# Sparse expert blocks: the next block's rows turned before the third up-projection, and copied before the third activation

## Chip, cores and metric

One NeuronCore of one Trainium2 chip. The metric is the device time of one launch of the whole program in microseconds (us); the time before is the median of three runs. The profile is of one execution of the same program, taken by the hardware profiler.

## What is computed

A small network of four pairs, each a mixing layer and a feed-forward layer, over 8192 tokens (8 images of 32x32) of 64 channels, in float32. The change lies in the feed-forward layers of the last two pairs ("ffn2" and "ffn3"), mixtures of eight experts of which each token uses two:

```python
logits = flat @ router_w.T
topk_probs, topk_idx = jax.lax.top_k(jax.nn.softmax(logits, -1), 2)
topk_probs = topk_probs / (topk_probs.sum(-1, keepdims=True) + 1e-9)
h = jax.nn.silu(einsum('nc,ehc->neh', flat, w1)) * einsum('nc,ehc->neh', flat, w3)   # hidden width 682
y = einsum('neh,ech->nec', h, w2)
out = einsum('ne,nec->nc', gates, y)                                                 # gates: topk_probs, else 0
```

## The kernel before, in words

The program runs eight stages one after the other (a mixing and a feed-forward stage for each pair), with a barrier between them. `sparse_stage` (line 825) is called twice, for "ffn2" and "ffn3", and each time computes only the two chosen experts of each token. Its first part normalizes, routes, and stores each token's row twice (once for each chosen expert) into a table `slots` in HBM, sorted by expert. GpSimd (POOL) issues these row stores, `store_row` at line 892, as indirect DMAs of one tile each: those of the first quarter of the tiles (32 stores) before the block loop, those of the second quarter (32) and of the last half (64) while the blocks already run. A stage then walks over 71 blocks of 256 rows, each with one expert. The blocks come in three phases, which begin at blocks 0, 9 and 25: a phase's rows are there once its row stores have landed.

Five queues run through the 71 blocks at once, each in its own program order, tied by semaphores.

**SyncE (SP)**, line 1211. For each block b: `load_weights(b)` (line 1235, 544 KB, four buffers; it waits until the downs of block b-4 are done) and then `load_x(b)` (line 1228, 66 KB, 26 buffers; it waits at blocks 9 and 25 for the row stores of the phase, at line 1224, and from block 26 on for the output stores of block b-26). The queue is in order: what waits at its head holds up all loads behind it.

**TensorE (PE)**, line 1270. For each block b, in this order:

```python
pe.wait_ge(x_copied, b + 1)                          # 1332
pe.wait_ge(w_loaded[b % WEIGHTS], ...)
up(b, 0); downs(b - 1, 0, 2)
up(b, 1); downs(b - 1, 2, BESIDE)
up(b, 2)                                             # 1340
turn_x(b + 1)                                        # 1342
turn_back(b - 2)                                     # 1344
```

`up(b, c)` (line 1295, 16 matmul instructions) makes part c of the hidden layer for both up-projections, in two PSUM buffers used in turn; so the n-th up waits until the product of n-2 has been taken (`hidden_done`). `downs` (lines 1310 and 1316) add the down-projection of the block before. `turn_x(b+1)` (line 1279, 16 instructions) transposes the next block's rows by products with an identity into columns 0 to 127 of two PSUM banks, `turn_ps`. `turn_back(b-2)` (line 1326, 8 instructions) transposes the output of two blocks ago into columns 128 to 191 of the same two banks. All of these use the array in quarters of 64x64.

**ScalarE (ACT)**, line 1349. For each block: the SiLU of parts 0 and 1 (line 1374), `keep_first(b-1)` (line 1363, first half of the down sums, after the downs are done), the SiLU of part 2, and `copy_x(b+1)` (line 1355): the turned rows from `turn_ps` to SBUF, which `up(b+1, 0)` reads. `copy_x(b+1)` waits for `turn_x(b+1)` and, so that two engines never use a bank at once, for `turn_back(b-2)`.

**VectorE (DVE)**, line 1380. For each block: the products of parts 0 and 1 (line 1407, SiLU times the other up-projection), `keep_y(b-1)` (line 1384), the product of part 2, and `gate(b-2)` (line 1393), which reads the output turned back from `turn_ps` and scales it by its gate. `gate(b-2)` waits for `turn_back(b-2)` and, because it reads the same banks, for `copy_x(b+1)` (line 1390). In the first eight blocks VectorE also makes the tables of the later phases.

**GpSimd (POOL)**, line 1256. After its row stores, for each block: two indirect stores of the gated output (line 1265).

After block 70 the results are read back and added to the tokens (line 1422).

Of the kernel before, what the change touches and what calls it, by code (L numbers as in the profile page):

```python
# [774 lines left out]
SLOT_BLOCKS = ALL_SLOTS  # L775
# [49 lines left out]
def sparse_stage(nc, sem, k, name):  # L825
    dram = k.dram
    blocks_of_rows = k.slots.rearrange("(b p j) c -> b p j c", p=P, j=SUB)
    with ExitStack() as ctx:
# [344 lines left out]
        with ExitStack() as inner:  # L1173
# [3 lines left out]
            def psi(n):  # L1177
# [15 lines left out]
            x_turned, x_copied, up_done, silu_done, hidden_done = (  # L1193
                sem(f"{name}_{n}") for n in ("x_turned2", "x_copied", "up_done", "silu_done", "hidden_done"))
            down_done, y_first, y_kept, turned_back, y_ready = (
                sem(f"{name}_{n}") for n in ("down_done", "y_first", "y_kept", "turned_back", "y_ready"))
# [73 lines left out]
            @block.tensor  # L1270
            def _(pe):
                def turn_x(b):
                    pe.wait_ge(x_loaded[b % HELD], 16 * (b // HELD + 1))
                    if b >= 4:
                        pe.wait_ge(y_ready, b - 3)
                    for j in range(SUB):
                        for t, tokens in enumerate(halves_of):
                            for copy in halves_of:
                                last = nc.tensor.matmul(turn_ps[copy, t, j * CH:(j + 1) * CH], xin[tokens, b % HELD, j, 0:CH],  # L1279
                                                        k.ident[tokens, tokens], start=True, stop=True)  # L1280
                    last.then_inc(x_turned, 1)

                def up(b, c):
                    n = UPS * b + c
                    if n >= 2:
                        pe.wait_ge(hidden_done, n - 1)
                    first, end = PARTS_OF_HIDDEN[c]
                    for at in range(first, end, BLOCK):
                        for w, inputs in enumerate(halves_of):
                            for side, out in enumerate(halves_of):  # L1290
                                whole = at < BESIDE * BLOCK
                                square = at // BLOCK * 2 + side if whole else SQUARES - 1
                                tokens = slice(0, BLOCK) if whole else slice(side * P, (side + 1) * P)
                                width = BLOCK if whole else P
                                last = nc.tensor.matmul(up_ps[w][n % 2][out, at - first:at - first + width],  # L1295
                                                        weights[inputs, b % WEIGHTS, square * CH:(square + 1) * CH],
                                                        turned[inputs, b % 2, tokens], start=True, stop=True)
                    last.then_inc(up_done, 1)

                def downs(b, first, end):  # L1300
                    if first == 0 and b >= 1:
                        pe.wait_ge(y_kept, b)
                    for s in range(first, end):
                        if s % 2 == 0:
                            pe.wait_ge(hidden_done, UPS * b + s // 2 + 1)
                        col = UP_COLS + s * CH
                        for r, inputs in enumerate(halves_of):
                            for j, out in enumerate(halves_of):
                                at = s * BLOCK + j * P
                                nc.tensor.matmul(y_ps[r][out, 0:P], weights[inputs, b % WEIGHTS, col:col + CH],  # L1310
                                                 hidden[inputs, b % 2, at:at + P], start=(s == 0),
                                                 stop=(s == BESIDE - 1 and r != j))
                    if end == BESIDE:
                        col, at = UP_COLS + BESIDE * CH, BESIDE * BLOCK
                        for r, rows in enumerate(halves_of):
                            last = nc.tensor.matmul(y_ps[r][rows, 0:P], weights[rows, b % WEIGHTS, col:col + CH],  # L1316
                                                    hidden[rows, b % 2, at:at + P], start=False, stop=True)
                        last.then_inc(down_done, 1)

                def turn_back(b):  # L1320
                    pe.wait_ge(y_kept, b + 1)
                    if b >= 1:
                        pe.wait_ge(y_ready, b)
                    for j, inputs in enumerate(halves_of):
                        for t, tokens in enumerate(halves_of):
                            last = nc.tensor.matmul(turn_ps[tokens, j, OUT], y_half[inputs, b % 2, tokens],  # L1326
                                                    k.ident[inputs, inputs], start=True, stop=True)
                    last.then_inc(turned_back, 1)

                turn_x(0)  # L1330
                for b in range(SLOT_BLOCKS):
                    pe.wait_ge(x_copied, b + 1)
                    pe.wait_ge(w_loaded[b % WEIGHTS], 16 * (b // WEIGHTS + 1))
                    up(b, 0)
                    if b >= 1:
                        downs(b - 1, 0, 2)
                    up(b, 1)
                    if b >= 1:
                        downs(b - 1, 2, BESIDE)
                    up(b, 2)  # L1340
                    if b + 1 < SLOT_BLOCKS:
                        turn_x(b + 1)
                    if b >= 2:
                        turn_back(b - 2)
                downs(SLOT_BLOCKS - 1, 0, BESIDE)
                turn_back(SLOT_BLOCKS - 2)
                turn_back(SLOT_BLOCKS - 1)

            @block.scalar
            def _(act):  # L1350
                def copy_x(b):
                    act.wait_ge(x_turned, b + 1)
                    if b >= 3:
                        act.wait_ge(turned_back, b - 2)
                    nc.scalar.copy(turned[:, b % 2, :].rearrange("p (j t i) -> p t j i", j=SUB, t=2),  # L1355
                                   turn_ps[:, :, 0:P].rearrange("p t (j i) -> p t j i", j=SUB))\
                        .then_inc(x_copied, 1)

                def keep_first(b):
                    act.wait_ge(down_done, b + 1)  # L1360
                    if b >= 2:
                        act.wait_ge(turned_back, b - 1)
                    nc.scalar.copy(y_half[:, b % 2, :], y_ps[0][:, 0:P]).then_inc(y_first, 1)

                copy_x(0)
                for b in range(SLOT_BLOCKS):
                    for c, (first, end) in enumerate(PARTS_OF_HIDDEN):
                        n = UPS * b + c
                        if c == 2 and b >= 1:
                            keep_first(b - 1)  # L1370
                        act.wait_ge(up_done, n + 1)
                        if n >= 2:
                            act.wait_ge(hidden_done, n - 1)
                        nc.scalar.activation(silu[:, n % 2, 0:end - first], up_ps[0][n % 2][:, 0:end - first],  # L1374
                                             ACT.Silu).then_inc(silu_done, 1)
                    if b + 1 < SLOT_BLOCKS:
                        copy_x(b + 1)
                keep_first(SLOT_BLOCKS - 1)

            @block.vector  # L1380
            def _(dve):
# [4 lines left out]

                def gate(b):
                    dve.wait_ge(turned_back, b + 1)
                    if b + 3 < SLOT_BLOCKS:
                        dve.wait_ge(x_copied, b + 4)  # L1390
                    if b >= HELD:
                        dve.wait_ge(y_stored[b % HELD], 2 * 16 * (b // HELD))
                    nc.vector.tensor_tensor(yout[:, b % HELD, :, :], turn_ps[:, :, OUT],  # L1393
                                            xin[:, b % HELD, :, CH].unsqueeze(2).to_broadcast([P, SUB, CH]),
                                            ALU.mult).then_inc(y_ready, 1)
# [3 lines left out]
                for b in range(SLOT_BLOCKS):  # L1399
# [11 lines left out]
                    if b < 8:  # L1411
                        (count_blocks, take_blocks, table_experts, table_places)[b % 4](ch, 1 + b // 4)
                keep_y(SLOT_BLOCKS - 1)
                gate(SLOT_BLOCKS - 2)
                gate(SLOT_BLOCKS - 1)
                n = 0

# [1911 lines left out]
```

## Time and profile before

| what | us |
|---|---|
| median of three runs | 2196.26 (2189.0 to 2198.67) |
| profiled execution: its time | 2183.37 |
| its span (first to last instruction) | 2181.5 |
| first block of ffn2 starts, last one starts | 1225.43, 1568.24 |
| first block of ffn3 starts, last one starts | 1800.06, 2142.66 |
| busy over the span: PE, DVE, ACT, POOL | 1492.4, 1199.8, 946.8, 595.5 |

A block starts where TensorE begins `up(b, 0)`. TensorE's granted clock is 1.00 (2.4 GHz) through the blocks but for the first microseconds of each stage, where it is 0.50 (1.2 GHz). "PE" rows are matmuls, "PEld" rows are the weight loads that go with them; "SPq" rows are the issues of DMAs.

### The profile page before, as it was taken

To read this page: it belongs to the slowest core of one execution; us is meant where nothing else is said; L and a number is where in the kernel's file an instruction comes from. 1 tells how busy PE (TensorE), PEld (TensorE's weight loads), DVE (VectorE), ACT (ScalarE), POOL (GpSimd) and SP (SyncE) were. 2 spreads that over 40 slices of the span, in tenths; PEclk is the share of its full clock that TensorE was granted. 3 is DMA by queue.
4 is the path that set the end of the run, shared out by engine and by line. 5 is a ranking of instruction groups with operands and counts; after the bars stand their busy time and mean duration, and the time that the engine had idled before them with its cause. 6 is when DMAs were issued, how large, how long until landed. Compare 5 with 4: busy or idle time off the path is not lost. (4 is left out here: it accounts for less than half of the span.)

```text
span 2181.5 us, 55530 instructions
## 1 busy us (share of the span) xinstructions
PE 1492.4 (68%) x23457; PEld 974.7 (45%) x23457; DVE 1199.8 (55%) x2418; ACT 946.8 (43%) x1715; POOL 595.5 (27%) x591
## 2 busy tenths in 40 slices
PE   2799996897899960302304588888746538888883
PEld 2433333345333340100103477777636437777773
DVE  5753336655633357488887554444462456444444
ACT  2566663333666633325124244444323424444441
POOL 0100000001000000000004777754443077777442
PEclk8899997996999965555555799999968759999997
DMA  1322210001232200000000455444367115555444
GB/s 42 80 63 78 75 53 21 1 1 42 72 87 69 78 14 0 0 0 0 0 0 25 127 156 156 155 154 150 98 157 156 24 57 163 157 156 157 152 144 149
DMA packets 109209, 178.38 MB, mean 82 GB/s; under 512 B 38074, under 2 KB 66490, under 8 KB 108450
## 3 DMA queue, kind: packets, MB, share of 16 engines
q1 hardware_dynamic: 91682, 156.85, 25.6%
q0 software_dynamic: 17280, 17.99, 2.5%
q8 instruction: 186, 3.05, 0.6%
q14 instruction: 61, 0.50, 0.1%
HBM read 150.06 MB, written 24.70 MB: 80 GB/s over the span
## 5 line engine op out<-in xcount | busy, mean ns | idle before, releaser
L1295 PE MATMUL ffn_up_ps<-ffn_turned,ffn_weights 64*64 64x256 f32 (+1 forms) x6816 | 454.4, 368 | 90.1 <-ACT ffn_turned L1355 86.0
L1407 DVE TENSOR_TENSOR ffn_hidden<-ffn_silu,ffn_up_ps 128x512 f32<-128x512 f32 (+1 forms) x426 | 274.0, 643 | 365.5 <-ACT ffn_silu L1374 352.7
L892 POOL DMA_INDIRECT slots<-ffn_rows,ffn_slot x256 | 255.8, 999 | 533.1 <-DVE ffn_slot L1005 386.0
L1374 ACT ACTIVATE ffn_silu<-ffn_up_ps 128x512 f32<-128x512 f32 (+1 forms) x426 | 239.4, 562 | 334.1 <-PE ffn_up_ps L1295 334.1
L746 ACT ACTIVATE ffn_hidden<-ffn_up_ps,ffn_b 128x512 f32<-128x512 f32 x512 | 310.3, 689 | 156.5 <-PE ffn_up_ps L638 156.4
L1295 PEld LDWEIGHTS ffn_up_ps<-ffn_turned,ffn_weights 64*64 64x64 f32 x6816 | 262.6, 134 | 154.4 <-ACT ffn_turned L1355 105.3
L1265 POOL DMA_INDIRECT results<-ffn_yout,ffn_xin x284 | 271.9, 957 | 209.0 <-DVE ffn_yout L1393 139.8
L638 PE MATMUL ffn_up_ps<-ffn_T,ffn_up_w 64*64 64x512 f32 x2048 | 253.7, 598 | 6.2 <-ACT ffn_hidden L746 6.2
L662 PE MATMUL ffn_y_ps<-ffn_hidden,ffn_down 64*64 64x512 f32 x2048 | 251.0, 601 | 6.2 <-DVE ffn_gated L530 5.8
L1310 PE MATMUL ffn_y_ps<-ffn_hidden,ffn_weights 64*64 64x128 f32 x5680 | 206.2, 269 | 0.0
L1310 PEld LDWEIGHTS ffn_y_ps<-ffn_hidden,ffn_weights 64*64 64x64 f32 x5680 | 179.5, 133 | 35.9 <-DVE ffn_hidden L1407 0.4
L530 DVE SCALAR_TENSOR_TENSOR ffn_gated<-ffn_y_ps,ffn_b,ffn_gates 128x512 f32<-128x512 f32 x112 | 79.5, 746 | 172.7 <-PE ffn_y_ps L662 172.7
L638 PEld LDWEIGHTS ffn_up_ps<-ffn_T,ffn_up_w 64*64 64x64 f32 x2048 | 91.6, 134 | 140.4 <-issue 87.6
L662 PEld LDWEIGHTS ffn_y_ps<-ffn_hidden,ffn_down 64*64 64x64 f32 x2048 | 82.3, 134 | 150.0 <-issue 94.8
L1279 PE MATMUL ffn_turned_ps<-ident,ffn_xin 64*64 64x64 f32 x2272 | 81.3, 226 | 31.4 <-DMA ffn_xin<-slots 31.4
L1279 PEld LDWEIGHTS ffn_turned_ps<-ident,ffn_xin 64*64 64x64 f32 x2272 | 69.1, 134 | 33.7 <-DMA ffn_xin<-slots 33.6
L539 DVE TENSOR_TENSOR ffn_y_total<-ffn_y_total,ffn_gated 128x512 f32<-128x512 f32 x112 | 77.0, 688 | 5.6
L1077 PE MATMUL ffn_turn_ps<-ident,D 128*128 128x128 f32 x64 | 17.1, 430 | 89.2 <-DVE D L944 89.2
L2197 PE MATMUL dc_conv_ps<-dc_fresh,dc_step_w 128*128 128x512 f32 x144 | 67.6, 617 | 8.8 <-DVE dc_fresh L2183 8.8
L2783 POOL MEMSET hyp_ones<- 128x128 f32 x1 | 0.2, 204 | 268.7 <-POOLq L3155 268.7
L1355 ACT COPY ffn_turned<-ffn_turned_ps 128x256 f32<-128x256 f32 x142 | 52.9, 372 | 44.5 <-PE ffn_turned_ps L1279 39.5
L2022 POOL MEMSET dc_first<- 128x128 f32 x1 | 0.2, 204 | 256.2 <-POOLq L3155 256.2
(415 smaller groups left out, 2081.7 us busy)
## 6 DMA issues: line engine op xcount, KB each, us to landing
ffn_weights<-in_ffn_weights SPq DMA_DIRECT2D x142, 544.0 KB
ffn_gates<-gate_rows SPq DMA_DIRECT2D x128, 256.0 KB
ffn_xin<-slots SPq DMA_DIRECT2D x142, 66.0 KB
sht_mix<-in_sht_weights SPq DMA_DIRECT2D x8, 1024.0 KB, 8.4
results<-ffn_yout,ffn_xin POOLq DMA_INDIRECT x284, 2.7
slots<-ffn_rows,ffn_slot POOLq DMA_INDIRECT x256
D<-results SPq DMA_DIRECT2D x16, 256.0 KB, 5.6
ffn_second<-results SPq DMA_DIRECT2D x16, 256.0 KB, 6.2
```

The costliest lines, as they stand in the source:

```text
L530: nc.vector.scalar_tensor_tensor(target, y_ps[half][:, :], b2[:, e:e + 1], gates[:, n % GATES, half, :], ALU.add, ALU.mult).then_inc(y_gat ...
L539: nc.vector.tensor_tensor(total[:, :], total[:, :], gated[:, half, :], ALU.add)\
L638: last = nc.tensor.matmul(up_ps[j][out, :], up_w[tokens, 2 * p + half, square * CH:(square + 1) * CH], T[tokens, g * NTOK:(g + 1) * NTOK], ...
L662: last = nc.tensor.matmul(y_ps[half][out, :], down[inputs, p, square, :], hidden[inputs, n % 2 * UNITS + square % 2 * 2 + th, :], start=(s ...
L746: nc.scalar.activation(hidden[:, n % 2 * UNITS + j, :], up_ps[j][:, :], ACT.Gelu, bias=b1[:, bias_at:bias_at + 1], scale=1.0).then_inc(hid ...
L892: nc.gpsimd.indirect_dma_start(k.slots, bass.IndirectOffsetOnAxis(slot[c][:, tile:tile + 1], 0), rows[c][:, tile, :], None).then_inc(row_s ...
L1265: nc.gpsimd.indirect_dma_start(k.results, bass.IndirectOffsetOnAxis(xin[:, b % HELD, j, CH + 1:CH + 2].bitcast(I32), 0), yout[:, b % HELD, ...
L1279: last = nc.tensor.matmul(turn_ps[copy, t, j * CH:(j + 1) * CH], xin[tokens, b % HELD, j, 0:CH], k.ident[tokens, tokens], start=True, stop ...
L1295: last = nc.tensor.matmul(up_ps[w][n % 2][out, at - first:at - first + width], weights[inputs, b % WEIGHTS, square * CH:(square + 1) * CH] ...
L1310: nc.tensor.matmul(y_ps[r][out, 0:P], weights[inputs, b % WEIGHTS, col:col + CH], hidden[inputs, b % 2, at:at + P], start=(s == 0), stop=( ...
L1374: nc.scalar.activation(silu[:, n % 2, 0:end - first], up_ps[0][n % 2][:, 0:end - first], ACT.Silu).then_inc(silu_done, 1)
L1407: nc.vector.tensor_tensor(hidden[:, b % 2, first:end], silu[:, n % 2, 0:end - first], up_ps[1][n % 2][:, 0:end - first], ALU.mult).then_in ...
```

## The change

TensorE turns the next block's rows before the third up instead of after it. ScalarE copies them between `keep_first` and the third SiLU instead of behind the third SiLU. The banks of `turn_ps` are kept apart in another way: the copy no longer waits for `turn_back`, but `turn_back` waits for the copy, and `gate` no longer waits for the copy (it waits for `turn_back`, which now comes after it).

```diff
 def turn_back(b):
     pe.wait_ge(y_kept, b + 1)
     if b >= 1:
         pe.wait_ge(y_ready, b)
+    pe.wait_ge(x_copied, min(b + 4, SLOT_BLOCKS))
...
     up(b, 1)
     if b >= 1:
         downs(b - 1, 2, BESIDE)
-    up(b, 2)
     if b + 1 < SLOT_BLOCKS:
         turn_x(b + 1)
+    up(b, 2)
     if b >= 2:
         turn_back(b - 2)
...
 def copy_x(b):
     act.wait_ge(x_turned, b + 1)
-    if b >= 3:
-        act.wait_ge(turned_back, b - 2)
...
-    if c == 2 and b >= 1:
-        keep_first(b - 1)
+    if c == 2:
+        if b >= 1:
+            keep_first(b - 1)
+        if b + 1 < SLOT_BLOCKS:
+            copy_x(b + 1)
     act.wait_ge(up_done, n + 1)
...
-    if b + 1 < SLOT_BLOCKS:
-        copy_x(b + 1)
...
 def gate(b):
     dve.wait_ge(turned_back, b + 1)
-    if b + 3 < SLOT_BLOCKS:
-        dve.wait_ge(x_copied, b + 4)
```

## Rows read from the trace of the kernel before

**Rows 1.** The page's costliest groups: line 1295, busy and mean ns, then idle before it

```profile
L1295 PE MATMUL ffn_up_ps<-ffn_turned,ffn_weights 64*64 64x256 f32 (+1 forms) x6816 | 454.4, 368 | 90.1 <-ACT ffn_turned L1355 86.0
...
L1295 PEld LDWEIGHTS ffn_up_ps<-ffn_turned,ffn_weights 64*64 64x64 f32 x6816 | 262.6, 134 | 154.4 <-ACT ffn_turned L1355 105.3
```

**Rows 2.** The chain that ended last, end of a late block of ffn3: start, us, what

```profile
2088.91 0.36 ACT ffn_silu L1374
...
2089.31 0.38 ACT ffn_turned L1355
```

**Rows 3.** The timeline of that block, and of the next one's start: start, us, engine

```profile
2084.92 1.09 PE L1295 MATMUL ffn_up_ps<-ffn_turned,ffn_weights 64*64 64x256 f32 x16 [0.55 <-ACT ffn_turned L1355]
...
2088.23 0.27 ACT L1363 COPY ffn_y_half<-ffn_y_ps 128x128 f32<-128x128 f32 x1 [0.25 <-PE ffn_y_ps L1316]
...
2088.50 0.41 PEld L1279 LDWEIGHTS ffn_turned_ps<-ident,ffn_xin 64*64 64x64 f32 x13
...
2088.57 0.27 PE L1295 MATMUL ffn_up_ps<-ffn_turned,ffn_weights 64*64 64x128 f32 x1
...
2088.87 0.75 SPq L1228 DMA_DIRECT2D ffn_xin<-slots  x1
...
2089.43 0.55 DVE L1407 TENSOR_TENSOR ffn_hidden<-ffn_silu,ffn_up_ps 128x384 f32<-128x384 f32 x1 [0.53 <-ACT ffn_silu L1374]
2089.73 0.64 PEld L1295 LDWEIGHTS ffn_up_ps<-ffn_turned,ffn_weights 64*64 64x64 f32 x16 [0.68 <-ACT ffn_turned L1355]
...
2090.98 0.69 PEld L1295 LDWEIGHTS ffn_up_ps<-ffn_turned,ffn_weights 64*64 64x64 f32 x16
```

**Rows 4.** Line 1355, who waited for it from block 25 on, ffn2 (1349 to 1569)

```profile
  PEld ffn_up_ps L1295: 33.6, 46
  PE ffn_up_ps L1295: 27.3, 46
```

**Rows 5.** The same of ffn3 (1922.5 to 2143.5): us in total, times

```profile
  PEld ffn_up_ps L1295: 34.7, 46
  PE ffn_up_ps L1295: 28.4, 46
```

**Rows 6.** Timeline, ffn3's last row store, and the load of block 25's rows in both stages

```profile
1914.15 0.96 POOL L892 DMA_INDIRECT slots<-ffn_rows,ffn_slot  x1 [0.30 <-issue]
...
1917.80 0.33 SPq L1228 DMA_DIRECT2D ffn_xin<-slots  x1
...
1343.99 0.33 SPq L1228 DMA_DIRECT2D ffn_xin<-slots  x1
```

**Rows 7.** Timeline of PE: block 25's rows turned, blocks 26 and 70 start, in both stages

```profile
1348.17 0.22 PE L1279 MATMUL ffn_turned_ps<-ident,ffn_xin 64*64 64x64 f32 x2
...
1354.55 1.09 PE L1295 MATMUL ffn_up_ps<-ffn_turned,ffn_weights 64*64 64x256 f32 x16 [0.71 <-ACT ffn_turned L1355]
...
1568.24 1.09 PE L1295 MATMUL ffn_up_ps<-ffn_turned,ffn_weights 64*64 64x256 f32 x16 [0.55 <-ACT ffn_turned L1355]
...
1921.67 0.22 PE L1279 MATMUL ffn_turned_ps<-ident,ffn_xin 64*64 64x64 f32 x2
...
1927.92 1.09 PE L1295 MATMUL ffn_up_ps<-ffn_turned,ffn_weights 64*64 64x256 f32 x16 [0.67 <-ACT ffn_turned L1355]
...
2142.66 1.09 PE L1295 MATMUL ffn_up_ps<-ffn_turned,ffn_weights 64*64 64x256 f32 x16 [0.55 <-ACT ffn_turned L1355]
```

**Rows 8.** Timeline, ffn3's first load of rows and their turn

```profile
1795.03 0.36 SPq L1228 DMA_DIRECT2D ffn_xin<-slots  x1
...
1797.20 0.71 PE L1279 MATMUL ffn_turned_ps<-ident,ffn_xin 64*64 64x64 f32 x16 [15.62 <-DMA ffn_xin<-slots]
```

**Rows 9.** Busy time by stretch: us, PE, PEld, DVE, ACT, POOL, PEclk, DMA share, GB/s

```profile
1578.00:1580.00 2.00, 0.00 (x0) 0.00 (x0) 0.00 (x0) 0.00 (x0) 1.49 (x2) 0.70 0.05 16
...
1803.00:1805.00 2.00, 1.85 (x40) 0.98 (x32) 0.98 (x2) 0.86 (x2) 1.69 (x2) 0.73 0.82 309
```

**Rows 10.** The chain that ended last, ffn3's first weights from issue to landing

```profile
1795.57 4.36 DMA ffn_weights<-in_ffn_weights
```

## Prediction

> **What bounds the kernel now.** I read the page's costliest groups first. The third ups, second ups and first ups of all blocks share line 1295, and before it TensorE stands idle for 86.0 us, its weight loads for 105.3 us, in both cases until line 1355, ScalarE's copy of the turned rows, has ended [rows 1]. No other wait of the block loops comes near that. The chain of waits then says where in a block this lies: third SiLU, copy, first up of the next block, with nothing between them [rows 2]. The timeline of one block puts times to it [rows 3]. From the start of its first up (2084.92) the third up ends at 3.92 (2088.57 + 0.27); the turns that follow on TensorE are over by 4.27 (4.82 less the idle 0.55 below); the copy starts at 4.39, since it stands behind the third SiLU in ScalarE's queue, and the next block starts at 4.82. TensorE idles 0.55 us of each such block, its weight loads 0.68. The reader is to see that the copy's own work needs none of that place: the rows it copies could have been turned any time after the last block's copy.
>
> Whether a shorter block shortens the stage is another view: the loads. The rows of block 25 are issued at 1343.99 in ffn2 and at 1917.80 in ffn3 [rows 6], and they are not late because of the blocks. The last row store of ffn3 is issued by GpSimd at 1914.15 and ends its 0.96 us at 1915.11; the load follows 2.69 us later, when that store has landed [rows 6]. GpSimd's stores go one after the other without a pause whatever TensorE does. So the start of block 25 is a fixed point of each stage, and blocks 0 to 24 can gain only the little slack that is left before it.
>
> **The change, part by part.**
>
> *The copy leaves the end of the block.* From block 26 to block 70, 44 blocks pass in each stage: 1568.24 - 1354.55 = 213.69 us, 4.857 each, in ffn2, and 2142.66 - 1927.92 = 214.74 us, 4.880 each, in ffn3 [rows 7]. What the 46 waits for the copy cost there is bounded by two rows of each stage. By TensorE's idle time they are 27.3 and 28.4 us, 0.59 and 0.62 a block; by that of the weight loads 33.6 and 34.7 us, 0.73 and 0.75 a block [rows 4, 5]. Taking the one or the other away leaves a block of 4.26 or of 4.13 us. The first row counts from the modelled end of the last turn, so it is the least that can be won; the second counts from its weight load, the most.
>
> The rule that decides between them is in the Trainium skill, "TensorE: Matmul & The Clock Gate", section "Part 2: What happens when you issue a matmul": the engine pulls weight loads ahead of matmuls still running, while the matmuls keep their order. By it alone a block would take the 4.13 us, and the sum below would be -65 us; by the idle time of the matmuls, -51. The trace bears the rule out only in part here: the stalled first up loads its first weights at 2089.73, 0.01 before its first matmul [rows 3], so nothing was pulled past the wait.
>
> *The turn moves ahead of the third up.* It is the same 16 instructions, now where the third up began: 0.64 us ahead of today's 3.58 (2088.50), since an up's 16 weight loads take 0.64, so at 2.95. 13 of their loads take 0.41 us, each 0.133, so they follow each other by (0.41 - 0.13) / 12 = 0.023 us, and the 16 by 0.37 us [rows 3]. The block keeps that cost, but the third up now ends at 3.92 + 0.37 = 4.29. Behind it hang the third SiLU and the third product. Today the product ends 1.14 us after the third up (2089.43 + 0.55 against 2088.84); so it will end at 5.43, and with 0.04 to pass the semaphore on (the copy ends at 2089.69, the first up loads at 2089.73 [rows 2]) be seen at 5.47. The second up of the next block waits for it, because it needs that PSUM buffer; it loads its first weights 1.24 us after its block's start (2090.98 against 2089.74) [rows 3]. So the block cannot be shorter than 5.47 - 1.24 = 4.23 us without a new wait, at the second up. This lies between the 4.13 and the 4.26, and I take 4.23.
>
> *The copy moves ahead of the third SiLU.* `keep_first` ends at 3.58 (2088.23 + 0.27) [rows 3], the turn at about 3.4 (2.95 + 0.37), so the copy runs from 3.58 to 3.96, at its 0.38 us [rows 2]. The third up ends at 4.29, so the SiLU behind the copy is not late: it has 0.33 us of cover. If the copy came later than that, each further tenth would be a tenth of the block.
>
> *The waits.* `turn_back` now waits for the copy: seen at 4.00, while TensorE reaches it when it has issued the turn and the third up, at 3.58 + 0.37 = 3.95. That is from nothing to 0.05, or to 0.09 if the turn itself issues faster. Behind it on TensorE is the next block's first up. With it the longest block would be 4.26 + 0.09 = 4.35 us. The copy loses its wait for `turn_back`, and `gate` its wait for the copy: both cost nothing and win nothing, as the gate starts only after the third product, at 5.4, where `turn_back` is long done, and nothing but GpSimd's store, with its slack, waits for the gate. If that cover went, the gate's time would fall into VectorE's next product.
>
> *Sum from block 26 on:* 44 x (4.857 - 4.23) + 44 x (4.880 - 4.23) = 27.6 + 28.6 = 56.2 us. With 4.13 it is 65, with 4.35 it is 46.
>
> *Blocks 0 to 25.* A load of rows takes 2.17 us from issue to the first turn (1795.03 to 1797.20) [rows 8]. Block 25's rows are then there at 1346.16 and 1919.97. The turn of these rows starts at 1348.17 and 1921.67 today [rows 7], so only 2.0 and 1.7 us are to be had, however fast the 25 blocks before go. They would go about 0.6 us faster each, so TensorE will stand for some 10 to 13 us in block 24. An idle TensorE loses its clock: after ffn2's last matmul the granted clock is 0.70 in the mean of 1578 to 1580, falling from 2.4 to 1.2 GHz, and ffn3 has the full clock back only within 1803 to 1805, at a mean of 0.73, so from 1804.1 on [rows 9]: 6.9 us after its first matmul at 1797.20 [rows 8], 4.1 after its first weights landed at 1799.93 [rows 10]. So some 4 to 7 us after each stall pass at 1.2 GHz, which costs half of them, 2.0 to 3.4 us. From the turn to block 26 took 6.38 and 6.25 us [rows 7]; now it is the rest of block 24 (4.23 - 2.95 = 1.3), one block of 4.23 and that penalty: 7.5 to 8.9. Block 26 then starts at 1353.7 to 1355.1 instead of 1354.55, and at 1927.5 to 1928.9 instead of 1927.92: between 1.3 us won and 1.5 us lost in all. I take zero.
>
> Sum: -56 us, bounds -44 to -67. The profiled execution took 2183.37 us, its span of 2181.5 and 1.9 around it; it would come to 2127. The median of the runs shown, 2196.26, lies 12.9 above it, and I subtract the same 56 there: **2140 us**.
>
> **The rivals.**
>
> *A new wait takes much of it.* `turn_back` stands in front of the next block and now depends on a copy that has no slack. Today some copies start late for reasons the trace shows poorly: the weight loads' wait at a block's start is 0.68 us in one block and on average 0.75 in ffn3 [rows 3, 5]. If the copy slips by 0.3 us, the block is 4.55: 44 x (0.307 + 0.330) = 28 us won, 2168. Against it: what made it late was in the queue behind the third SiLU and the wait for `turn_back`, both gone.
>
> *The fixed point is not fixed.* If block 25's rows came earlier too, all blocks would gain: 86.0 to 105.3 us [rows 1], 2091 to 2110, some 2100. Against it, the load that waits 2.69 us behind GpSimd's last store [rows 6].
>
> *Nothing comes of it.* If the third product's chain were longer than I read it, by 0.6 us, the second up would wait as long as the first does now: 2196. The 1.14 us are measured, so it has little room.
>
> *Slower: rows that land late.* The turn now stands in front of the third up and of the third SiLU, so a late load of rows stops both. SP issues block b's rows 3.95 us into block b-3 (2088.87) behind 544 KB of weights [rows 3]; they are needed 2.95 us into block b-1, so 2P - 1.0 after issue, 7.4 us at P = 4.23, where today it is 2 x 4.82 + 3.58 - 3.95 = 9.3. Should they take longer than 2 x 4.87 - 1.0 = 8.7 us, the block would be longer than now; at 9.2 us it is 5.10 and the change costs 88 x 0.23 = 20 us: 2216. Against it: the first weights of ffn3 land 4.36 us after their issue, with other loads under way [rows 10].
>
> **How the numbers follow.** The forecast has 0.70, the new wait 0.14, the early block 25 0.06, nothing 0.06, slower 0.04. The range takes the forecast's bounds (2129 to 2152), reaches up to the new wait at 2168, and some way down towards 2100, as the runs shown already differ by 9.7 us: 2120 to 2168, with little over 0.15 left out. About 0.5%, 11 us, is what a measurement of this kernel can tell from no change. Faster: 0.70 + 0.14 + 0.06 = 0.90; same 0.06; slower 0.04.
>
> **What would show it.** Right: the copy's line gone from the list of what line 1295 waits for; late blocks 4.15 to 4.3 us apart; a wait of 10 us or more in line 1279 for block 25's rows in each stage, with the clock at 1.2 GHz behind it; block 26 starting within 1.5 us of today; small waits of line 1295 on line 1407 or of line 1326 on line 1355. Wrong: no such stall, or blocks above 4.5 us with line 1326 waiting for line 1355 in each, or line 1279 waiting for its rows in many blocks.

## The result, and the profile after

The kernel after takes 2129.74 us (median of 4 runs, 2121.06 to 2133.45) where the kernel before, beside it, takes 2195.11: a ratio of 0.971, 95% interval 0.9685 to 0.9738. That is 58 to 69 us less. The forecast was 2140, 56 us less.

In the listing after, the turn of the output is line 1327, ScalarE's copy of the turned rows line 1354, `keep_first` 1362, the SiLU 1376, the product 1405; the ups (1295), the turn of the rows (1279) and the loads (1228, 1235) keep their lines. First the groups of the page that answer to [rows 1], and the turn's own:

```profile
L1295 PE MATMUL ffn_up_ps<-ffn_turned,ffn_weights 64*64 64x256 f32 (+1 forms) x6816 | 450.2, 366 | 5.5 <-DMA ffn_weights<-in_ffn_weights 3.0
...
L1295 PEld LDWEIGHTS ffn_up_ps<-ffn_turned,ffn_weights 64*64 64x64 f32 x6816 | 286.0, 135 | 32.7 <-issue 9.2
...
L1279 PE MATMUL ffn_turned_ps<-ident,ffn_xin 64*64 64x64 f32 x2272 | 89.6, 230 | 53.3 <-DMA ffn_xin<-slots 53.3
```

The 90.1 us for which TensorE stood ahead of its ups are 5.5, and the copy is all but gone as their releaser: over matmuls and weight loads together, line 1295 waits for it three times, 2.4 us in all. In their place 53.3 us appear in front of the turn, waiting for rows. Part of those are the two stage starts, up to 15.9 us each (before: 15.62 [rows 8]); nearly all of the rest is the stall before block 25.

The timeline of one late block of ffn3 after, which answers to [rows 2, 3]; columns as there:

```profile
2042.14 1.09 PE L1295 MATMUL ffn_up_ps<-ffn_turned,ffn_weights 64*64 64x256 f32 x16
...
2045.38 0.67 PEld L1295 LDWEIGHTS ffn_up_ps<-ffn_turned,ffn_weights 64*64 64x64 f32 x14
...
2045.45 0.27 ACT L1362 COPY ffn_y_half<-ffn_y_ps 128x128 f32<-128x128 f32 x1 [0.26 <-issue]
...
2045.68 0.37 ACT L1354 COPY ffn_turned<-ffn_turned_ps 128x256 f32<-128x256 f32 x1
2045.83 0.28 DVE L1384 TENSOR_TENSOR ffn_y_half<-ffn_y_ps,ffn_y_half 128x128 f32<-128x128 f32 x1
...
2046.16 0.24 PEld L1327 LDWEIGHTS ffn_turned_ps<-ident,ffn_y_half 64*64 64x64 f32 x8
2046.19 0.34 PE L1327 MATMUL ffn_turned_ps<-ident,ffn_y_half 64*64 64x64 f32 x8
2046.30 0.67 PEld L1295 LDWEIGHTS ffn_up_ps<-ffn_turned,ffn_weights 64*64 64x64 f32 x16
2046.33 0.49 ACT L1376 ACTIVATE ffn_silu<-ffn_up_ps 128x384 f32<-128x384 f32 x1 [0.28 <-PE ffn_up_ps L1295]
2046.33 1.09 PE L1295 MATMUL ffn_up_ps<-ffn_turned,ffn_weights 64*64 64x256 f32 x16
2046.85 0.55 DVE L1405 TENSOR_TENSOR ffn_hidden<-ffn_silu,ffn_up_ps 128x384 f32<-128x384 f32 x1 [0.74 <-ACT ffn_silu L1376]
...
2047.55 0.72 PEld L1295 LDWEIGHTS ffn_up_ps<-ffn_turned,ffn_weights 64*64 64x64 f32 x16
```

The block takes 2046.33 - 2042.14 = 4.19 us. The copy ends at 3.91 in it (2046.05); 0.11 later the turn back loads its weights, 0.14 after that the first up, and the next block has begun. No bracket marks idle time on TensorE here. What limits this block is therefore not to be read from a list of waits; the experiments had to say it.

The stall before block 25, on the timelines of SP and of TensorE in both stages, answers to [rows 6, 7]:

```profile
1333.16 0.33 SPq L1235 DMA_DIRECT2D ffn_weights<-in_ffn_weights  x1
1348.73 0.33 SPq L1228 DMA_DIRECT2D ffn_xin<-slots  x1
...
1350.58 0.71 PE L1279 MATMUL ffn_turned_ps<-ident,ffn_xin 64*64 64x64 f32 x16 [11.11 <-DMA ffn_xin<-slots]
...
1357.19 1.09 PE L1295 MATMUL ffn_up_ps<-ffn_turned,ffn_weights 64*64 64x256 f32 x16
...
1898.25 0.71 PE L1279 MATMUL ffn_turned_ps<-ident,ffn_xin 64*64 64x64 f32 x16 [9.77 <-DMA ffn_xin<-slots]
...
1905.72 1.09 PE L1295 MATMUL ffn_up_ps<-ffn_turned,ffn_weights 64*64 64x256 f32 x16
```

SP issues the weights of block 25 at 1333.16 and then stands for 15 us at the load of its rows, until GpSimd's stores are through (the last row store ends at 1347.24); TensorE stands 11.11 us in ffn2 and 9.77 in ffn3. It then works at half its clock, which answers to [rows 9] (busy time by stretch, columns as there):

```profile
1343.00:1347.00 4.00, 0.00 (x0) 0.00 (x0) 0.00 (x0) 0.00 (x0) 3.08 (x4) 0.51 0.08 25
1347.00:1351.00 4.00, 0.42 (x16) 0.42 (x20) 0.00 (x0) 0.00 (x0) 3.09 (x4) 0.50 0.29 63
1351.00:1353.00 2.00, 2.00 (x43) 1.48 (x39) 0.00 (x0) 0.75 (x2) 1.39 (x3) 0.50 0.70 268
1353.00:1355.00 2.00, 2.00 (x48) 1.50 (x44) 1.06 (x3) 0.71 (x2) 1.50 (x2) 0.91 0.36 67
1355.00:1357.00 2.00, 2.00 (x68) 1.71 (x60) 1.26 (x3) 1.23 (x3) 1.59 (x2) 1.00 0.86 280
```

A granted clock of 0.50 is the level of 1.2 GHz; 1.00, that of 2.4, is back some 2.8 us after the turn at 1350.58 (a mean of 0.91 over 1353 to 1355 puts the rise at 1353.4). In ffn3 it is back later, some 4.6 us after the turn at 1898.25 (0.50 until 1902, a mean of 0.78 over 1902 to 1904).

### The profile page after: what moved, and what is told of

Same layout as the page of the kernel before. It is cut to its first block and busy times, and to the rows that moved or that the text cites. A ratio compares the mean times of both kernels' runs of the same rounds, so it can differ in the third digit from the quotient of the medians.

```text
span 2131.6 us, 55344 instructions
## 1 busy us (share of the span) xinstructions
PE 1499.5 (70%) x23457; PEld 1014.4 (48%) x23457; DVE 1203.9 (56%) x2418; ACT 950.2 (45%) x1715; POOL 593.4 (28%) x591
## 3 DMA queue, kind: packets, MB, share of 16 engines
q8 instruction: 186, 3.05, 0.6%
## 5 line engine op out<-in xcount | busy, mean ns | idle before, releaser
L1295 PEld LDWEIGHTS ffn_up_ps<-ffn_turned,ffn_weights 64*64 64x64 f32 x6816 | 286.0, 135 | 32.7 <-issue 9.2
L1310 PE MATMUL ffn_y_ps<-ffn_hidden,ffn_weights 64*64 64x128 f32 x5680 | 219.3, 270 | 0.1
L1310 PEld LDWEIGHTS ffn_y_ps<-ffn_hidden,ffn_weights 64*64 64x64 f32 x5680 | 199.5, 133 | 20.2 <-issue 0.9
L1279 PE MATMUL ffn_turned_ps<-ident,ffn_xin 64*64 64x64 f32 x2272 | 89.6, 230 | 53.3 <-DMA ffn_xin<-slots 53.3
L1279 PEld LDWEIGHTS ffn_turned_ps<-ident,ffn_xin 64*64 64x64 f32 x2272 | 74.3, 136 | 57.2 <-DMA ffn_xin<-slots 56.6
```

## The experiments

Ratios stand against the kernel before, run beside each. "Block" is the spacing of the third SiLUs in undisturbed late blocks; "mean" is the same over blocks 26 to 70. The kernel before has 4.81 to 4.82 and 4.86 to 4.88, the kernel after 4.19 and 4.23 (ffn2) and 4.26 (ffn3).

**Each half of the change alone.** On the kernel before, only TensorE's order:

```diff
-    up(b, 2)
     if b + 1 < SLOT_BLOCKS:
         turn_x(b + 1)
+    up(b, 2)
```

> Theory A (the place of the copy in ScalarE's queue is what bounded a block; the turn's place matters only as what the copy waits for): the copy still stands behind the third SiLU, and the third up now ends 0.37 us later because the turn is ahead of it, so third SiLU, copy and next block are all 0.37 us later. Block about 5.2 us in place of 4.82, in all 142 blocks: 48 to 55 us slower than before, about 2245. Rival B (the turn's earlier place alone frees the path, since the rows are there earlier): blocks of 4.2 to 4.5 us, 2130 to 2165.

And all of the change but that:

```diff
-    if b + 1 < SLOT_BLOCKS:
-        turn_x(b + 1)
     up(b, 2)
+    if b + 1 < SLOT_BLOCKS:
+        turn_x(b + 1)
```

> The turn stays behind the third up; the copy stands before the third SiLU, with the changed kernel's waits. Theory A: the copy cannot start before the turn ends at 4.2 us in the block, ends at 4.57, turn_back on TensorE waits for it until 4.61 and the next block starts at about 4.79: 0.03 to 0.08 us won a block, 3 to 10 us in all, about 2188. Line 1327 waits for the copy some 0.4 us in each block. Rival C (the copy's place alone is the gain): 4.2 to 4.4 us a block, 2130 to 2150.

The early turn alone takes 2212.24 us, ratio 1.0086 [1.0057, 1.0116], block 5.03; the early copy alone 2190.07, ratio 1.0001 [0.9974, 1.0028], block 4.84. The waits of TensorE, first of the early turn alone, over the whole run (us in total, times, longest):

```profile
PE ffn_up_ps L1295 <- ACT ffn_turned L1355: 108.3, 140, 0.9
```

and of the early copy alone:

```profile
PE ffn_turned_ps L1327 <- ACT ffn_turned L1354: 80.0, 136, 0.7
```

Neither half gains anything; together they gain 63 us (by the ratio, 0.9712). With the turn alone, the third up and its SiLU come later and the copy still stands behind that SiLU. With the copy alone, it waits for a turn that is still behind the third up, and `turn_back`, which now waits for the copy, stands in place of the first up: 80.0 us. The price of the early turn was overstated, though. Its block is 0.21 us longer (5.03 against 4.82), where 0.37 was reckoned; in the timeline the turn's matmuls overlap the end of the downs and the start of the third up.

**Is there cover left for the copy?** On the kernel after, one more copy of 256 columns by ScalarE, into a tile that nothing reads, just ahead of the copy:

```diff
     if b + 1 < SLOT_BLOCKS:
+        nc.scalar.copy(spare[:, :, :], rows[0][:, 0:4, 0:CH])
         copy_x(b + 1)
```

> The changed kernel with one more ScalarE copy of 256 columns (0.3 to 0.4 us, into a buffer nobody reads) ahead of each copy of the turned rows. Theory A with turn_back as the new tight place: the copy's slack is under 0.1 us, so turn_back waits 0.25 to 0.35 us in each block, which is 4.45 to 4.55 us long: 22 to 30 us slower than the changed kernel, about 2156; the stall for block 25's rows (11.1 and 9.8 us in the changed kernel) shrinks to 2 to 5 us, because its end is fixed by GpSimd's row stores. If the fixed point does not exist, all 142 blocks pay: 36 to 50 us, about 2173. Rival D (the copy has ample cover): 2130, stalls unchanged.

2145.96 us, ratio 0.9803 [0.9758, 0.9848], block 4.43. Its timeline, the end of a block of ffn3 (its lines stand one further down, those behind the added copy two):

```profile
2050.15 0.41 ACT L1373 COPY ffn_spare<-ffn_rows 128x256 f32<-128x256 f32 x1
...
2050.45 0.38 ACT L1355 COPY ffn_turned<-ffn_turned_ps 128x256 f32<-128x256 f32 x1
...
2050.94 0.24 PEld L1328 LDWEIGHTS ffn_turned_ps<-ident,ffn_y_half 64*64 64x64 f32 x8 [0.35 <-DVE ffn_y_half L1386]
...
2051.11 1.09 PE L1296 MATMUL ffn_up_ps<-ffn_turned,ffn_weights 64*64 64x256 f32 x16
```

The copy starts at 3.77 in its block (the next block, at 2051.11, is 0.66 behind it, of 4.43) where it started at 3.54: 0.23 later, and the block is 0.24 longer. So no cover is left at all: the slip goes into the block one to one, through `turn_back`. The copy ends at 2050.83 and the weight load of line 1328 follows 0.11 later, the same 0.11 as in the kernel after. The row names VectorE's line 1386 as the releaser, but that instruction ended at 2050.65, 0.29 ahead; of the waits in front of `turn_back` the copy's came last. The time rises by 0.009 of before, 20 us, where 88 blocks x 0.24 give 21; 22 to 30 were expected, from a block of 4.45 to 4.55. The first 25 blocks pay nothing for it: the stall in ffn2 shrinks from 11.11 to this (2 to 5 expected):

```profile
1343.90 0.70 PE L1280 MATMUL ffn_turned_ps<-ident,ffn_xin 64*64 64x64 f32 x16 [6.69 <-DMA ffn_xin<-slots]
```

**Is block 25 a fixed point, and what fixes it?** The rows of the last half of the tiles (64 stores, needed from block 25 on) are split in two phases, at blocks 25 and 41, and the last 32 stores are given to GpSimd two at a time between the output stores of the first blocks; the tables follow.

```diff
-LANDED = ((0, SPLIT), (SPLIT, 2 * SPLIT), (2 * SPLIT, TILES))
+LANDED = ((0, SPLIT), (SPLIT, 2 * SPLIT), (2 * SPLIT, 3 * SPLIT), (3 * SPLIT, TILES))
...
 for b in range(SLOT_BLOCKS):
+    if b < SPLIT:
+        for c in (0, 1):
+            store_row(3, c, LANDED[3][0] + b)
     pool.wait_ge(y_ready, b + 1)
```

On the kernel after:

> The changed kernel with the blocks in four phases instead of three (the last half of the row stores cut in two, blocks 25 to 40 need only the first 64 of the 96 stores that follow the loop's start) and the last 32 row stores taken in turn with the first output stores. Theory A (block 25's rows, fixed by GpSimd's row stores, eat what blocks 0 to 24 gain): both stalls of line 1279 are gone, and the microseconds at 1.2 GHz behind them: 20 to 26 us faster than the changed kernel, about 2107. Rival E (blocks 0 to 24 gain nothing for another reason, as the tables on VectorE or the loads of weights): 2126 to 2134.

On the kernel before:

> The fourth phase and the stores of the last quarter's rows spread over the blocks, put on the kernel before instead of the kernel after (there it took 28.5 us away). Theory (the row stores hold the stage up only once the blocks are shorter): before, block 25's rows came 2.0 and 1.7 us ahead of their turn, so there is nothing to take away; within 5 us of before, about 2191, blocks still 4.86 apart. Rival (the four phases bring their 28 us by themselves, whatever the block takes): about 2165.

And on the kernel after, four phases but all row stores still ahead of the first output store:

```diff
-for i in (1, 2):
+for i in (1, 2, 3):
     for tile in range(*LANDED[i]):
```

> The kernel after with four phases, but all row stores still ahead of GpSimd's first output store. Theory (GpSimd's queue is what holds the stage up, not the table's phase alone): block 25 no longer waits, but block 26's rows go into the buffer of block 0, whose output store stands behind the 64 last row stores; the wait moves one block on, still some 10 us in each stage, and the time stays at about 2128. Rival (the load of block 25 waiting for all stores was the only obstacle): about 2101, as with the stores spread out.

On the kernel after: 2101.21 us, ratio 0.9595 [0.9554, 0.9637], and no wait for rows near block 25. From the first third SiLU to the last, ffn2 takes 298.1 us where the kernel after takes 310.5, and ffn3 301.0 where it takes 312.9: 24 us, the two stalls (20.9) and what the half clock behind them cost (3.1, worked out below). On the kernel before: 2190.8 us, ratio 1.0004 [0.9979, 1.0028]. The same edit is worth 24 us after the change and nothing before it, so it is the shorter block that made GpSimd's stores a bound. With the stores first: 2125.09, ratio 0.9706 [0.9673, 0.9739], as the kernel after. There, the queue of SP (timeline) and TensorE one block further on show where the wait went:

```profile
1332.69 0.33 SPq L1237 DMA_DIRECT2D ffn_weights<-in_ffn_weights  x1
1346.66 0.33 SPq L1230 DMA_DIRECT2D ffn_xin<-slots  x1
...
1348.47 0.71 PE L1281 MATMUL ffn_turned_ps<-ident,ffn_xin 64*64 64x64 f32 x16 [7.56 <-DMA ffn_xin<-slots]
```

and the waits of SP in that stretch (1300 to 1370):

```profile
SPq L1230 <- DMA results<-ffn_yout,ffn_xin: 17.1, 2, 13.5
```

The rows of block 26 go into the buffer of block 0, whose output store stands behind all row stores in GpSimd's queue: 13.5 us for SP, 7.56 for TensorE (10 were expected). So the queue of GpSimd is the fixed point, not the phase that block 25 belongs to.

**What sets the 4.19 us?** The kernel after with the turn one step earlier still, and the copy ahead of `keep_first`:

```diff
+if b + 1 < SLOT_BLOCKS:
+    turn_x(b + 1)
 if b >= 1:
     downs(b - 1, 2, BESIDE)
-if b + 1 < SLOT_BLOCKS:
-    turn_x(b + 1)
 up(b, 2)
...
-if b >= 1:
-    keep_first(b - 1)
 if b + 1 < SLOT_BLOCKS:
     copy_x(b + 1)
+if b >= 1:
+    keep_first(b - 1)
```

> The kernel after with the next block's rows turned one step earlier still, between the second up and the second downs, and copied ahead of the first half of the down sums instead of behind it. Theory A (the block of 4.19 us is set by the wait of the turn back for the copy: its first weights load 0.11 us after the copy's end, where 0.13 to 0.19 earlier would be possible): the copy ends some 0.5 us earlier, the block falls to about 4.08, where the second up would wait for the third product; 88 x 0.11 = 10 us less than after, 2120, with a longer stall before block 25. Theory B (TensorE's own work fills the 4.19 us): no change, about 2130, blocks 4.19 apart.

And the same with four phases:

> The same earlier turn and copy on the version with four phases, where no stall takes the gain of the first 25 blocks. Theory A: 142 x 0.11 = 15 us less than the 2101 of that version, about 2086. Theory B: no change, about 2101.

2119.59 us, ratio 0.9677 [0.9648, 0.9706], and with four phases 2091.38, ratio 0.9543 [0.9512, 0.9575], well under both kernels. The block is 4.05 in both. The first by itself lies within the noise of the kernel after (0.9712), but its two stages are shorter by 5.7 and 4.5 us, the 10 expected. The timeline of the first, at a block's end:

```profile
2022.08 0.37 ACT L1354 COPY ffn_turned<-ffn_turned_ps 128x256 f32<-128x256 f32 x1
...
2022.88 0.14 PEld L1327 LDWEIGHTS ffn_turned_ps<-ident,ffn_y_half 64*64 64x64 f32 x2
...
2022.96 0.29 DVE L1384 TENSOR_TENSOR ffn_y_half<-ffn_y_ps,ffn_y_half 128x128 f32<-128x128 f32 x1
...
2023.86 0.56 DVE L1405 TENSOR_TENSOR ffn_hidden<-ffn_silu,ffn_up_ps 128x384 f32<-128x384 f32 x1 [0.61 <-ACT ffn_silu L1376]
...
2024.47 0.64 PEld L1295 LDWEIGHTS ffn_up_ps<-ffn_turned,ffn_weights 64*64 64x64 f32 x16
2024.48 1.09 PE L1295 MATMUL ffn_up_ps<-ffn_turned,ffn_weights 64*64 64x256 f32 x16
```

The copy now ends 0.43 us ahead of the turn back, and the block loses 0.14 us: theory A. TensorE's own work does not fill 4.19 us; the wait for the copy did. One other instruction ends just ahead of the turn back in the kernel after, `keep_y` (line 1384, at 2046.11, 0.05 ahead of it). It is not what is waited for: the turn back takes the output of two blocks ago, and here it begins at 2022.88, before that `keep_y` has started (2022.96). What limits the 4.05 is argued, not tried: the third product ends at 2024.42, the second up loads 0.05 later, and its first weights and its first matmul are 0.01 apart, the mark of an up that has waited, as in [rows 3]. With four phases the stages lose 10 us where 15 were expected and the shorter block would give 20. Blocks 26 to 70 give 5.3 and 5.2 of that, and the first blocks nothing, largely because block 9, which begins the second phase, has become a fixed point like block 25. TensorE now waits for its rows, 2.78 us in ffn2 (2.35 in ffn3), where four phases alone show no such wait in ffn2 and one of 1.03 us in ffn3. From the timeline of the early turn with four phases:

```profile
1273.88 0.71 PE L1284 MATMUL ffn_turned_ps<-ident,ffn_xin 64*64 64x64 f32 x16 [2.78 <-DMA ffn_xin<-slots]
```

From the third SiLU of block 7 to that of block 8, behind the turn of block 9's rows, it is 8.71 and 6.63 us in place of 4.05. (The same wait takes 2.03 and 1.81 us with the early turn alone.)

**The long blocks.** Here and there a block of the kernel after takes 4.6 to 5.2 us. In the longest, TensorE waits for nothing that the profile names (timeline of the kernel after, ffn2, 1433 to 1435):

```profile
1433.95 0.42 PEld L1295 LDWEIGHTS ffn_up_ps<-ffn_turned,ffn_weights 64*64 64x64 f32 x11 [0.83 <-issue]
1433.96 0.87 PE L1295 MATMUL ffn_up_ps<-ffn_turned,ffn_weights 64*64 64x256 f32 x11 [0.37 <-issue]
```

They come at the same places in the kernel after, with four phases and with the early turn: behind the third SiLU of blocks 43 and 56 in ffn2, of 37, 49 and 62 in ffn3, in nearly every case. The DMA view has a queue of instructions (186 packets, 3.05 MB, so 16 KB each). Mostly it brings a packet every 4 to 5 us, about one to a block; before this stall there is one at 1424.0 to 1424.5 and the next only at 1431.5 to 1432. Between them, 1424.5 to 1431.5 (packets, MB, share of 16 engines; no instruction queue among them):

```profile
q1 hardware_dynamic: 574, 1.25, 56.0%
q0 software_dynamic: 188, 0.19, 8.4%
```

and then:

```profile
q8 instruction: 1, 0.02, 12.0%
```

Of these five places, four lie within 2 us behind a packet that is 6.5 to 7.3 us behind the one before it; the one at block 37 follows two packets that are 5.8 and 5.9 behind. A further packet, 7.0 us behind at 1380.7 in ffn2, has no long block after it. The kernel before has such packets too (none of this queue from 1427.3 to 1435.2), and no long block behind them.

If the packet stood behind a whole load of weights, halving that load should help. On the version with four phases:

```diff
 def load_weights(expert, b, half):
     if b >= WEIGHTS:
-        sp.wait_ge(down_done, b - WEIGHTS + 1)
+        if half == 0:
+            sp.wait_ge(down_done, b - WEIGHTS + 1)
+        else:
+            sp.wait_ge(up_done, UPS * (b - 2) + 1)
...
 load_weights(experts[b - first], b, 0)
 if b > 0:
     load_x(places[b - first], b)
+load_weights(experts[b - first], b, 1)
```

> The version with four phases (2101, ratio 0.9595), with each block's 544 KB of weights loaded in two halves of 272 KB, the second issued about 2 us after the first, when the first up of two blocks earlier is done. Theory (the longer blocks, such as 5.17 instead of 4.19 us, in which TensorE waits for nothing but its instructions, come where a 16 KB packet of instructions stands behind a whole load of weights): a packet now waits behind half as much at most, the long blocks go; the mean of blocks 26 to 70 falls from 4.25 and 4.265 to about 4.20, and the kernel by most of the 9.8 us that its blocks take above 4.20 in sum: about 2092, ratio 0.955. Rival (those blocks have another cause): the same places stay long, 2101, ratio 0.9595.

The control, without the second wait:

> The same two halves, both issued at once with the rows between them: the control, as many transfers as with the gap, but still one burst. Theory (the burst holds the instructions back): no change against the version with four phases, about 2101, ratio 0.9595, long blocks at the same places. Rival (smaller transfers by themselves let the instructions in): like the halves with a gap, about 2092.

And the halves with a gap on the early turn:

> The halves with a gap on the version with four phases and the earlier turn (2091, ratio 0.9543), whose blocks take 14.5 us above 4.05 each in sum, the wait of block 9 left out. Theory: most of that goes, about 2079, ratio 0.949. Rival: 2091, ratio 0.9543.

The halves give 2103.0 us, ratio 0.9592 [0.9566, 0.9618]; the control 2107.69, 0.9616 [0.9581, 0.9651]; the halves on the early turn 2088.26, 0.9542 [0.9518, 0.9566]. None differs from its base. With the gap, only one block from 26 on is above 4.5 us, five without the halves, and the mean falls from 4.25 and 4.27 to 4.21 and 4.22; but the control's means are 4.26 and 4.23, so it shares part of that, and its two longest, 4.72 and 4.82 us in ffn2, come with no packet more than 5.5 us behind the one before; and in ffn3 the first 24 blocks of the version with the gap take 107.8 us instead of 104.3, which gives it back. On the early turn the two stages of the profiled execution are 6.9 us shorter (581.9 against 588.8), which the ratios do not bear out. This is inconclusive: that late instruction packets go with the long blocks is seen in most of them, that the weights hold the packets back is not shown, and no time was won where 9 and 12 us were expected.

## Why the prediction was right

**The wait that goes.** As forecast: the copy is no longer what TensorE's ups wait for. From block 26 to block 70, third SiLU to third SiLU, 44 blocks take 186.1 and 187.4 us, 27.6 and 27.4 less than before; the forecast was 27.6 and 28.6.

**The size of the block was right, but not the reason given for it.** The forecast took 4.23 us from the product's chain (third up 0.37 later, second up waits). The third up came only 0.20 later (its SiLU at 4.19 in the block, 3.99 before), and by that same chain the block would have been 5.47 - 0.17 - 1.24 = 4.06, which is the 4.05 of the earlier turn. What stands above it in the kernel after is the other wait of the forecast, `turn_back` for the copy. Its end was placed well (seen at 4.00; measured 4.02), but it was priced only as an addition of 0 to 0.09 to the longest block. It should have been carried on to the next block's start: 4.00, and 0.17 for the turn back ahead of the first up's matmuls (2046.33 - 2046.16), is 4.17 by itself. Two errors, a term too large by 0.17 and a chain not followed to its end, left the number where it was, which is luck. The means of 4.23 and 4.26 lie as near to the forecast by luck too: an undisturbed block takes 4.19, and the rest is long blocks, which were not foreseen. (The forecast's -51 us for a block of 4.26 is a slip: its own terms give 44 x (0.597 + 0.620) = 53.5. Nothing else rests on it.)

**The 0.33 us of cover for the SiLU** was not where it mattered: the SiLU does idle 0.28 us behind the copy, but the copy has another customer, `turn_back`, with none. The slip of 0.23 us cost 0.24 a block. The rival of a new wait was therefore right in its mechanism, already at work, and wrong in its size of 0.3.

**Block 25.** Right: the stall of 10 to 13 us came as 11.11 and, just short of it, 9.77, and the first 25 blocks gained next to nothing from their own shortening. The way from turn to block 26 took 6.61 and 7.47 us against 7.5 to 8.9 forecast: at full clock it would be 5.5 (1.3 of block 24 and one of 4.19), so the half clock cost 1.1 and 2.0 us, not 2.0 to 3.4: it lasted 2.8 and 4.6 us behind the turn, not 4 to 7. The load of the rows was also issued earlier, 119.1 us after the stage's first turn in both stages instead of 121.2 and 120.6; the fixed point moved by 1.5 to 2 us. GpSimd's pace is not the reason: its last row store ends 117.6 to 117.9 us after the first turn in both stages of both kernels. What shrank is the stretch from that end to the load, 3.49 and 2.69 us before, 1.49 and 1.37 after; so a store can land sooner than the 2.69 of the forecast. Before, the weights of block 25 had been issued 4 to 5 us ahead of the load, after, 13 to 16 us; that the store lands sooner without them beside it is not tested. With the slack of 2.3 and 2.0 us between load and turn used up, block 26 came 4 and 2 us earlier where zero was forecast. That is outside the 1.5 us that the forecast gave as a sign of being right.

**The sum.** 55 us from the blocks and 6 from the start make 61 in the profiled executions, against 56. The profiled execution itself fell by 50 (2183.37 to 2133.45) and the medians by 65; the 11 us between 61 and 50 lie in other stages, which the change doesn't touch: the first turn of ffn2 comes 6.8 us later (1229.65 against 1222.84), and from ffn2's last third SiLU to the first turn of ffn3 it is 229.7 us against 225.0.

**The rule of the Trainium skill** on weight loads pulled ahead ("TensorE: Matmul & The Clock Gate", "Part 2: What happens when you issue a matmul") gave a block of 4.13 by the forecast. The trace again bears it out only in part: while nothing waits, second ups load about 0.10 us ahead of their matmuls (2047.55, and 2047.65 in the timeline); behind a semaphore the lead is 0.03 (line 1327) or 0.01.

**The rivals.** The fixed point holds as long as GpSimd's queue does; freed from it (four phases, 2101) the kernel comes to the 2100 that this rival gave. No row landed late in late blocks, so the turn's early place cost nothing there.

## What to carry to other kernels

Moving work off the end of a loop needs all its links at once: half of this change cost 0.9%, the other half gave nothing, and both together gave 2.9%. When a wait is moved, follow the new one from its release to the start of the next iteration, and compare that with the other chains; a wait of some 0.15 us may not be listed at all, and a small delay added to its producer shows whether it is there. And look for what paces the loop from outside: here the stores of one queue took back some 24 us, which four phases returned.

## What was not expected of the hardware

An engine that waits for nothing that the profile names may be waiting for its instructions. The Trainium skill, "Runtime: NRT & Kernel Launch", section "Instruction fetch mechanics", says that instructions are fetched in 16 KiB blocks while earlier ones run, at a cost that is mostly hidden. The packets here have that size. The trace of the kernel before agrees: there even a packet 8 us behind the one before it is followed by no long block, and each block leaves TensorE 0.55 us idle. In the kernel after, which has no such idle time, a packet 7 us behind goes with 0.83 us of waiting weight loads.

A wait also has more than one price on TensorE: the turn back's first weight load follows the end of the copy by 0.11 us, the first up's in the kernel before by 0.04 [rows 2, 3]. Why is open.
